# Tokens in the attention's row order, a variance turned by one column, and one store a group

## The diff under test

Tokens are kept as (c r) in `hw` and `htok`; `hh` and `hl` of the projections still come out as (r c), and `hh` and `hl` of the linear layer as (c r). The product with `perm` on the attention's output is dropped, and `ot` is added to `htok` directly. The variance, now by rows (c r), is turned to (r c) by a product of `perm` with one column, inside the query product, after four of the eight last passes. The attention's product moves from behind the query product to between its eighth and ninth pass, the turning of its output ahead of the values, all 24 passes of which now follow it. VectorE's order in a step follows suit, `powers_first` moves to the end, and one store per group takes the place of four.

```diff
+        by_head = lambda t: t[:, :, :].rearrange("p k (r c) -> p k r c", r=R)
+        by_batch = lambda t: t[:, :, :].rearrange("p k (c r) -> p k r c", r=R)
+        VAR = Q[:, QKV:QKV + 1]
...
                 def store(n):
                     wait("y_ready", n)
-                    for r in range(R):
-                        sp.dma_start(out[:, bass.ds((n - 1) * R + (1 + r), 1), :].rearrange("c o n -> c (o n)"),
-                                     E[C * r:C * r + C, :]).then_inc(s["y_out"], 16)
+                    sp.dma_start(out[:, bass.ds((n - 1) * R + 1, R), :], E[:, :]).then_inc(s["y_out"], 16)
...
 # ScalarE, h_transposed
-                    out_, src = (hw[w][:, :, :].rearrange("p k (r c) -> p r k c", r=R),
+                    out_, src = (hw[w][:, :, :].rearrange("p k (c r) -> p r k c", r=R),
                                  T[:, :].rearrange("p (r k c) -> p r k c", r=R, k=K))
...
-                    a_.activation(hh[w][:, :, :], hw[w][:, :, :], ACT.Copy).then_inc(s["hi_done"], 1)
+                    a_.activation(by_head(hh[w]), by_batch(hw[w]), ACT.Copy).then_inc(s["hi_done"], 1)
...
 # TensorE
                 def queries_keys_lo(n, w):
                     pe.wait_ge(s["lo_done"], n)
-                    run(queries_keys(group(w))[2 * K:]).then_inc(s["qk_done"], 1)
+                    run(queries_keys(group(w))[2 * K:2 * K + VAR_AT])
+                    pe.wait_ge(s["vt_ready"], n)
+                    pe.wait_ge(s["mean_ready"], n)
+                    mm(VAR, perm, mv1[:, 1:2], start=True, stop=True, skip_group_check=True).then_inc(s["var_turned"], 1)
+                    run(queries_keys(group(w))[2 * K + VAR_AT:]).then_inc(s["qk_done"], 1)
 
                 def values_first(n, w):
                     pe.wait_ge(s["vt_ready"], n)
+                    pe.wait_ge(s["var1_ready"], n + 1)
                     run(value_passes(group(w))[:V_FIRST])
...
                     m.then_inc(s["ott_done"], 1)
-                    mm(OTOK[:, :], perm, ot[:, :], start=True, stop=True).then_inc(s["otok_done"], 1)
...
                         h_by_token(i + 1, 1 - u)
-                        queries_keys_hi(i + 1, 1 - u)
+                        queries_keys_hi(i + 1, 1 - u, 0, K)
+                        attention(i)
+                        queries_keys_hi(i + 1, 1 - u, K, 2 * K)
...
                         queries_keys_lo(i + 1, 1 - u)
...
-                    if attend:
+                    if attend and not load:
                         attention(i)
-                    if load:
-                        values_first(i + 1, 1 - u)
...
                     if attend:
                         attention_turned(i)
                     if load:
+                        values_first(i + 1, 1 - u)
                         values_second(1 - u)
...
 # VectorE
-                    signal(v.tensor_tensor(hl[w][:, :, :], hw[w][:, :, :], hh[w][:, :, :].bitcast(F32), ALU.subtract), "lo_done", n)
+                    signal(v.tensor_tensor(by_head(hl[w]), by_batch(hw[w]), by_head(hh[w]).bitcast(F32), ALU.subtract), "lo_done", n)
...
+                def variance_first(n, tok):
+                    dve.wait_ge(s["htok_ready"], n)
+                    statistics(tok, bn[:, 0, :])
+                    signal(v.bn_aggr(mv1[:, :], bn[:, 0, :]), "mean_ready", n)
+
+                def variance_turned(n):
+                    dve.wait_ge(s["var_turned"], n)
+                    dve.wait_ge(s["rs1_ready"], n)
+                    signal(v.tensor_scalar(var1, VAR, EPS, None, ALU.add), "var1_ready", n + 1)
...
                     for q, ks in enumerate(k_halves):
-                        c = hw[w][:, ks, :].rearrange("p m (r c) -> p m r c", r=R)
-                        by_token = OT[:, q, :].rearrange("p (c r) -> p r c", r=R).unsqueeze(1).to_broadcast([P, J, R, C])
-                        signal(v.tensor_tensor(c, c, by_token, ALU.add), "c_ready", 2 * (n - 1) + (q + 1))
-                    added_by_token(n, htok[w])
+                        c = hw[w][:, ks, :]
+                        signal(v.tensor_tensor(c, c, OT[:, q, :].unsqueeze(1).to_broadcast([P, J, P]), ALU.add),
+                               "c_ready", 2 * (n - 1) + (q + 1))
+                    added_by_token(htok[w], ot[:, :])
...
                     if load:
                         variance_first(i + 1, htok[1 - u])
+                    if attend:
+                        attention(i)
+                    if load:
+                        variance_turned(i + 1)
+                        queries_keys(i + 1)
+                    if attend:
+                        attended(i, u)
+                    if load:
+                        values(i + 1)
...
                     if ahead:
                         powers_first(i + 2)
-                    if load:
-                        queries_keys(i + 1)
-                    if attend:
-                        attention(i)
-                    if attend:
-                        attended(i, u)
-                    if ahead:
                         powers_second(i + 2)
-                    if load:
-                        values(i + 1)
```

More of the change, by code:

```diff
@@ L47, in held_by @@
     return before[-1] if before else None
-F1_FIRST, F1_SECOND, V_FIRST, CLS_SPLIT = 2, 16, 14, 12
+F1_FIRST, F1_SECOND, V_FIRST, CLS_SPLIT, VAR_AT = 2, 16, 14, 12, 4
 C_ID, C_PERM, C_MV, C_MQ, C_MK, C_POW = 0, 128, 256, 260, 264, 268
@@ L257, in tower @@
         names = """x_in term_ready powers_ready q_ready tok_done hi_done whole_done lo_done trans_done htok_ready
-                 var1_ready rs1_ready qk_done qk_evac v_done vt_ready vb_ready qk_written qk_in
+                 var1_ready rs1_ready mean_ready var_turned qk_done qk_evac v_done vt_ready vb_ready qk_written qk_in
                  kb_ready qb_ready s_done sub_done exp_done et_ready o_done ot_ready ott_done otok_done
@@ L386, in _ @@
                 steps(sp, start, step)
-                sp.wait_ge(s["y_out"], 64 * LAST)
+                sp.wait_ge(s["y_out"], 16 * LAST)
                 sp.wait_ge(s["cls_out"], 16)
@@ L552, in start @@
                     query_bias()
-                    scale_first(1)
                     term(2)
@@ L556, in start @@
                     powers_second(2)
+                    scale_first(1)
                     cls_queries()
@@ L860, in cls_projected, with queries_keys_hi @@
                     run(value_passes((c1h, c1l, of_token))).then_inc(s["v_done"], 1)
-                def queries_keys_hi(n, w):
+                def queries_keys_hi(n, w, first_=0, last=2 * K):
                     pe.wait_ge(s["hi_done"], n)
                     pe.wait_ge(s["qk_evac"], n)
-                    run(queries_keys(group(w))[:2 * K])
+                    run(queries_keys(group(w))[first_:last])
                 def queries_keys_lo(n, w):
                     pe.wait_ge(s["lo_done"], n)
-                    run(queries_keys(group(w))[2 * K:]).then_inc(s["qk_done"], 1)
+                    run(queries_keys(group(w))[2 * K:2 * K + VAR_AT])
[3 more added lines that the diff above has]
+                    run(queries_keys(group(w))[2 * K + VAR_AT:]).then_inc(s["qk_done"], 1)
                 def values_first(n, w):
                     pe.wait_ge(s["vt_ready"], n)
+                    pe.wait_ge(s["var1_ready"], n + 1)
                     run(value_passes(group(w))[:V_FIRST])
@@ L949, in output_first @@
                     run(first_half[2 * K:]).then_inc(s["f0_done"], 1)
-                    pe.wait_ge(s["otok_read"], n + 1)
                     run(second_half(w)[:F1_FIRST])
@@ L1092, in step @@
                         run(cls_output(0)).then_inc(s["cls_product"], 1)
-                    if attend:
+                    if attend and not load:
                         attention(i)
-                    if load:
-                        values_first(i + 1, 1 - u)
-                    if attend and not load:
                         run(cls_output(1)[:CLS_SPLIT])
@@ L1117, in signal, with statistics @@
                     dve.wait_ge(s[name], count)
-                def variance(t, stats, mv, var, name, count):
+                def statistics(t, stats):
                     for i in range(2):
@@ L1122, in variance @@
                     dve.sem_inc(s["dve_passed"])
+                def variance(t, stats, mv, var, name, count):
+                    statistics(t, stats)
                     link(v.bn_aggr(mv[:, :], stats))
@@ L1141, in h_lo, with cls_variance_first @@
                         dve.wait_ge(s["f1_done"], n - 2)
-                    signal(v.tensor_tensor(hl[w][:, :, :], hw[w][:, :, :], hh[w][:, :, :].bitcast(F32), ALU.subtract), "lo_done", n)
[L1144 to L1151, removed]
+                    signal(v.tensor_tensor(by_head(hl[w]), by_batch(hw[w]), by_head(hh[w]).bitcast(F32), ALU.subtract), "lo_done", n)
+                def cls_variance_first():
+                    dve.wait_ge(cls_in, 2 * 16)
```

(23 more changed lines are left out.)

## The program it belongs to

```python
h = _L0_tok_ref(A_abslog, A_phase, x, 1024)               # (32, 64, 1024)
h = concatenate([broadcast(cls_tok), h], axis=1)          # (32, 65, 1024)
h = h + attn(layernorm(h))      # scores = einsum('bsdh,bseh->bsde', q, k) / sqrt(32), softmax over e
h = h + ffn(layernorm(h))       # x W^T + bias + sum_e w_e (x A_e) B_e
```

## Baseline

| what | value |
|---|---|
| median of 3 runs | 550.25 us |
| the profiled execution's own time | 549.3 us |
| its span in the profile | 547.5 us |
| mean granted TensorE clock | 0.977 |
| TensorE matmul (PE) busy | 502.2 us, 92% |
| TensorE weight load (PEld) busy | 457.1 us, 83% |
| VectorE (DVE) busy | 406.8 us, 74% |
| GpSimd (POOL) busy | 242.4 us, 44% |
| ScalarE (ACT) busy | 217.9 us, 40% |
| chain that ended last, by engine | PE 79%, DVE 13%, DMA 3%, ACT 3% |

### One profiled run, no edit

The page is one execution under the profiler, slowest core; times in us unless marked ns, Lnnn a source line. Parts: engine busy times, 40 slices in busy tenths (PEclk is TensorE's granted clock), DMA queues, the critical chain, the costliest instruction groups (busy, mean ns, idle before and its releaser), DMA issues.

```text
span 547.5 us, 11400 instructions
## 1 busy us (share of the span) xinstructions
PE 502.2 (92%) x4610; PEld 457.1 (83%) x4610; DVE 406.8 (74%) x516; ACT 217.9 (40%) x292; POOL 242.4 (44%) x203
## 2 busy tenths in 40 slices
PE   2566967988999999999999999999999999999996
PEld 1223426968999999999999999999999999999996
DVE  3969846449888878778888777778777778887663
ACT  1243555363525265435253643434342525352400
POOL 0007742431576664545857545544352616150322
PEclk9987878999999999999999999999999999999999
DMA  8952200111030212121112121212122120203011
GB/s 347 406 217 56 79 11 1 26 30 40 12 77 20 69 41 57 40 41 49 41 48 51 40 50 40 49 40 50 41 49 51 38 57 29 57 20 65 14 41 48
DMA packets 50013, 34.68 MB, mean 63 GB/s; under 512 B 35856, under 2 KB 44176, under 8 KB 49456
## 3 DMA queue, kind: packets, MB, share of 16 engines
q1 hardware_dynamic: 49280, 31.73, 21.1%
q10 hardware_dynamic: 688, 2.32, 1.1%
HBM read 21.30 MB, written 12.75 MB: 62 GB/s over the span
## 4 chain that ended last, share of the span: by engine, by line
PE 79%; DVE 13%; DMA 3%; ACT 3%; issue 1%; ACTq 0%; DVEq 0%
PE F L824 28%; PE Q L824 27%; PE T L842 6%; PE T L884 4%; DMA lora_b<-in_fb 3%; PE HT L851 2%; PE F L920 2%; PE Q L959 2%; PE F L959 2%; DVE pm L1136 1%; PE F L931 1%; PE T L959 1%; PE T L933 1%; DVE bn L1121 1%; DVE hl L1237 1%
## 5 line engine op out<-in xcount | busy, mean ns | idle before, releaser
L824 PE MATMUL F<-fh,hh 128*128 128x256 f32 x512 | 105.5, 287 | 0.0
L824 PE MATMUL F<-fl,hh 128*128 128x256 f32 x512 | 102.6, 282 | 0.0
L824 PE MATMUL Q<-wh,hh 128*128 128x256 f32 x384 | 88.9, 297 | 0.0
L824 PE MATMUL Q<-wl,hh 128*128 128x256 f32 x384 | 83.2, 282 | 0.0
L824 PEld LDWEIGHTS F<-fh,hh 128*128 128x128 f32 x512 | 78.6, 189 | 1.5
L824 PEld LDWEIGHTS F<-fl,hh 128*128 128x128 f32 x512 | 78.7, 188 | 0.0
L524 POOL TENSOR_TENSOR QA<-qkc,cst 128x1024 f32<-128x1024 f32 x16 | 33.8, 2110 | 94.7 <-DMA qkc<-qk_scratch 82.8
L824 PE MATMUL F<-fh,hl 128*128 128x256 f32 x512 | 68.6, 287 | 0.0
L670 ACT ACTIVATE hh<-hw 128x512 fp32r<-128x512 f32 x32 | 20.2, 632 | 117.9 <-DVE hw L1234 116.5
L824 PEld LDWEIGHTS F<-fh,hl 128*128 128x128 f32 x512 | 64.0, 188 | 0.7
L824 PEld LDWEIGHTS Q<-wh,hh 128*128 128x128 f32 x384 | 63.4, 189 | 1.1
(11 more groups left out here) (237 smaller groups left out, 881.1 us busy)
## 6 DMA issues: line engine op xcount, KB each, us to landing
out_rows<-E SPq DMA_DIRECT2D x64, 128.0 KB, 2.1
stage<-in_wt SPq DMA_DIRECT2D x4, 1024.0 KB, 10.6
ring<-in_wq SPq DMA_DIRECT2D x8, 512.0 KB, 12.6
qk_scratch<-qk SPq DMA_DIRECT2D x16, 256.0 KB, 3.0
qkc<-qk_scratch SPq DMA_DIRECT2D x16, 256.0 KB, 2.6
wsum<-in_wkv SPq DMA_DIRECT2D x1, 2048.0 KB, 21.4
xc<-in_x SPq DMA_DIRECT2D x32, 64.0 KB, 2.3
lora_a<-in_fa ACTq DMA_DIRECT2D x1, 1024.0 KB, 12.6
```

The costliest lines, as they stand in the source:

```text
L824: m = mm(dst[:, at:at + 256], take(t, k), a[:, k, cols.start + at:cols.start + at + 256], start=(n == 0 and at == 0), stop=(n == 3 * K - 1 ...
```

## Forecast, written ahead of the run

TensorE was taken to set the pace, about 26 us a group; 0.7 to 1.3 us lost less 0.3 us gained, about 0.6 us net, over 15 groups 9 us on 550 us: 558 us, 8 in 10 between 544 and 573 us.

## On the chip

Change in run time: +6.9%.

The changed kernel takes 589.64 us (median of 4 runs, 588.11 to 589.87) against 550.93 us before, run beside it: a ratio of 1.0692, 95% interval 1.066 to 1.0725. It is slower by 6.9%; the forecast was 558 us, with 8 chances in 10 between 544 and 573 us.

What follows compares the result with a forecast made beforehand.

Steps and rivals of the forecast that it cites:

- Strided accesses cost ScalarE time: ScalarE's token write and read for the rounded copy: 0.75 to 1.0 ns more an element, some 0.8 us on 1,024.
- TensorE waits 0.5 to 1.3 us a group for them: Before the first query product, 0.28 us slack: about 0.5 us wait with the read alone slower, 1.3 us with the write too.
- The gain of 0.3 us a group, 5 us in all: On TensorE: reordering product and transpose wait dropped, one-column product added; 0.3 to 0.35 us a group, 5 us over 15 groups.
- 0.2 to 0.4 us for the turned variance: Query evacuation, before the transfers feeding the scores, waits for turned variance and GpSimd's power: 0.2 to 0.4 us a group.
- 0.25 us for the product: On TensorE: the added one-column product of the variance with its weight loads costs about 0.25 us a group.
- 0.45 + 0.15: On TensorE, a group: 0.45 us from the dropped reordering product, 0.15 us from no longer waiting for the attention's transpose.
- free steps: ScalarE's step of four floats costs nothing, only the gain is left: about 545 us; faster by over 0.5% given 0.30.

## Looking back

### Why the direction was right and the size wrong

The forecast was slower, 558 us; the kernel takes 589.64 us. The main cause of the loss is ScalarE's two token copies with a step of four floats: they take 2.05 and 2.08 us instead of 1.03 and 1.06 us. With plain accesses put back the changed kernel took 560.15 us, 29.5 us less, and with nothing but the strided accesses put into the kernel before that one took 580.62 us, 29.9 us more. VectorE's remainder was changed with the copies in both runs; TensorE waited for the copies and not for it. Most of the rest is the turned variance, whose new way delays the queries.

**Strided accesses cost ScalarE time.** Right. The prediction read it from two other instructions and put it at 0.75 to 1.0 ns an element, 0.8 us on 1,024. It is 1.02 us, for the write as for the read.

**TensorE waits 0.5 to 1.3 us a group for them.** This is the term that was mis-sized. The mechanism stands: 0.28 us of slack between the rounded copy and the first query product. But 2 x 1.02 - 0.28 = 1.76 us, and the kernel before with the strided accesses alone has groups longer by 1.77 us. With plain accesses the changed kernel's groups are still 0.73 us longer than before; the two make up the 2.48 us by which a group grew. The prediction hedged between one slow copy and two, though the change gives both the step, and took a price near the lower end of its own; both are slow, in full. Its sum also lost a part on the way: 0.5 to 1.3 us of waiting and 0.2 to 0.4 us for the variance make 0.7 to 1.7 us, and it went on with 0.7 to 1.3 us.

**The gain of 0.3 us a group, 5 us in all, less 0.2 to 0.4 us for the turned variance.** The second half failed. With plain accesses and VectorE's powers back in their old place the kernel took 556.79 us, 6 us more than before; with the variance taken directly as well, and so without the one-column product, 545.26 us. The variance's product and way together cost 11.5 us, or 0.77 us a group on average, where the prediction took 0.25 us for the product and 0.2 to 0.4 us for the way. The product was sized about right: with it the last eight passes of the query product take 2.30 us, without it 2.08 us. The rest, some 0.55 us a group, is the way. The one-column product stands in the middle of these passes, VectorE has to add to its result, GpSimd has to take the power, and only then are the queries evacuated, 1 us after the attention's last step instead of right behind it. From there two transfers of 3.0 and 2.6 us and 2.1 us of copies stand ahead of the scores. It is not a steady price: in the traced execution with plain accesses and powers moved back, two of 13 groups hold 5.8 of the 6.6 us by which these groups are longer than before. In these two GpSimd, its power late, has other work to do before it forms the queries; TensorE waits 1.95 and 2.19 us for the scores, and its granted clock is 0.5 for 3.4 us behind each wait. The prediction's allowance has no term for either.

The gain exists, and its size came out by luck. Without the variance's product and way the kernel is 5.3 us faster than before, and the prediction's gain was 5 us; but that was with the one-column product paid for. Without it, its terms add up to 0.45 + 0.15 = 0.6 us a group, 9 us over 15 groups. That the attention's product moved ahead leaves TensorE less work to fill the time before the scores with; whether that costs something by itself, and what the single store gives, was not tried apart.

**The strongest way to be faster: free steps, about 545 us.** With plain accesses and all else as changed the kernel took 560.15 us, so it would not have come out: moving VectorE's power products back takes 3.4 us off that, and the variance taken directly another 11.5 us.

**The start was left out of the sum.** Ahead of the steady groups the engines work one behind the other, and 6.1 us of the 38.8 us are lost there: the third token product starts at 150.59 us instead of 144.50 us. The strided accesses are enough for it, as in the kernel before with these alone it starts at 150.69 us. Without them the rest of the change still moves it to 147.26 us, and taking the variance directly does not bring it back (148.99 us with the turned variance, 148.87 us without, both with the powers moved back). The change also lets GpSimd take the first group's power only behind the second group's power products in the start; what that costs was not tried apart.

The new place of VectorE's power products was a fair suspect after the result, as the chain of waits runs through both of them. It is not the cause: with the powers moved back and all else as changed the kernel took 588.05 us. The waits for the scores grew from 4.6 to 7.1 us as those for VectorE fell from 4.2 us to none.

### What to carry to other kernels

Before an index order is turned for free by an engine's access pattern, look for the longest stretch in which that engine stands between two products of the bounding one, and double its time: here two copies of 1 us each had 0.3 us of slack. A scalar that has to be turned, summed or raised to a power is cheap in busy time (here 0.28, 0.17 and 0.55 us) and dear in latency; count the steps from it to the first transfer that needs it, and look at what else the engines on that way do in single groups. When the chain of waits names several instructions, take one away and see whether another way of the same length stands behind it, before calling it the cause.

### What the runs showed of the hardware

A step of 16 bytes in SBUF costs ScalarE here as much as the element itself: 1,024 elements in 2.05 us written and 2.08 us read so, against 1.03 and 1.06 us, about 1 ns an element. VectorE's subtraction with one strided input of three accesses goes from 1.23 to 2.03 us. The Trainium skill, "Advanced Engine Details and Errata", SBUF Cachelines, says that SBUF has cachelines of 16 bytes and that going to a different one with each access pays a penalty. A step of 16 bytes is just that, and the rows agree. From PSUM the same step was free for VectorE: the attention's sum read it so before the change and plainly after, at 687 ns each.

VectorE's second power product, with both inputs in SBUF, takes 1.22 us alone and 2.80 us in ten of the 16 groups of the changed kernel, where it starts while GpSimd forms the queries' product. In one group GpSimd's product ran from 433.60 to 435.86 us and VectorE's from 434.14 to 436.94 us, to 1.08 us past GpSimd's end; it is 1.08 us in all ten. The Trainium skill, "SBUF — State Buffer", Who interferes with whom, says that a VectorE instruction with two inputs in SBUF contends with a GpSimd instruction that reads SBUF, through a read interface that they share. This group agrees. With both power products moved out of the way the kernel gained 3.4 us with plain accesses, and nothing clear of the spread with strided ones.

Behind a wait of about 2 us TensorE's granted clock fell to 0.5 (1.2 GHz) for 3.4 us in some groups and not in others. With plain accesses and the powers moved back it fell behind waits of 1.95 and 2.19 us, with the variance direct as well behind one of 1.84 us; in the changed kernel it stayed at 1.0 behind waits of 1.81 and 1.82 us.
